# Issuing the four rotary exchange transfers from POOL instead of from SyncE

### What is the reference?

```python
xn = layernorm(x)
q, k, v = xn @ Wq.T + bq, xn @ Wk.T + bk, xn @ Wv.T + bv     # split in 16 heads
q, k = q * cos + rotate_half(q) * sin, k * cos + rotate_half(k) * sin
s = softmax(q @ k.T / 8) @ v  ->  @ Wo.T + bo
# gated feed-forward on quantized grids (act_qdq: 16 bit, lpbq_dequant: 4 bit, blocks of 32)
up, gate = act_qdq(x @ w_up.T), act_qdq(x @ w_gate.T)
g = silu(act_qdq(act_qdq(gate * sigmoid(gate)) * up) @ w_down.T)
y = x + s * g
```

### Which lines change?

The four exchange transfers are issued by POOL (`nc.gpsimd`), directly ahead of the squares of the same task, and no longer by SyncE. The wait for the add of the task before moves with them. Beside attention the exchange stood at the same step offset (5) in SyncE's program as the squares do in POOL's.

```diff
-    def sp_rotate(q):
-        SY.wait_ge(a_kb, q + 1)
+    def pl_rotate(q):
+        PL.wait_ge(a_kb, q + 1)
         if q >= 1:
-            SY.wait_ge(p_add, q)
+            PL.wait_ge(p_add, q)
         for r in range(4):
-            SY.dma_start(T2B[32 * r:32 * r + 32, :], KB[32 * (r ^ 1):32 * (r ^ 1) + 32, :]).then_inc(ld_rot, 16)
+            PL.dma_start(T2B[32 * r:32 * r + 32, :], KB[32 * (r ^ 1):32 * (r ^ 1) + 32, :]).then_inc(ld_rot, 16)

     def pl_sq_t1(q):
         g = TASKS[q][3]
-        PL.wait_ge(a_kb, q + 1)
+        pl_rotate(q)
         if q >= 1:
             PL.wait_ge(pe_nrm, q)
-            PL.wait_ge(p_add, q)
         PL.tensor_tensor(SQB, KB, KB, ALU.mult).then_inc(p_sq, 1)
...
     # sp_front
-                if q is not None:
-                    sp_rotate(q)
...
     # sp_attn
-            if n - 5 in STEP_TASK:
-                sp_rotate(STEP_TASK[n - 5])
```

### What did one profiled run look like?

How to read it: one execution, slowest core, us unless ns; L and a number is a source line. 1 busy time by engine, 2 the same in 40 slices (tenths; PEclk the granted TensorE clock), 3 DMA queues, 4 the chain that set the end, 5 groups by cost and what they waited for, 6 DMA issues and landing times.

```text
span 2129.2 us, 40848 instructions; the slowest of 8 cores (2098.9 to 2129.2 us)
## 1 busy us (share of the span) xinstructions
PE 1789.0 (84%) x10688; PEld 666.4 (31%) x10688; DVE 1384.8 (65%) x2112; ACT 1386.8 (65%) x1603; POOL 900.2 (42%) x728
## 2 busy tenths in 40 slices
PE   4877868999999999999999998987667566659998
PEld 2333322333333333333333332232222222224443
DVE  5656667667767757888888888656556455413444
ACT  2332337888788878888988998897668667710011
POOL 2666551345667565556655654544344300000000
PEclk9898988999999999999999999998879888879999
DMA  5444432455556656776677677657887798874785
GB/s 140 117 126 111 123 107 63 142 142 154 153 147 169 164 126 167 199 206 189 183 204 210 180 187 216 170 129 217 225 212 210 170 259 205 225 180 118 188 226 166
DMA packets 284993, 363.20 MB, mean 171 GB/s; under 512 B 115938, under 2 KB 193762, under 8 KB 284642
## 3 DMA queue, kind: packets, MB, share of 16 engines
q1 hardware_dynamic: 283186, 357.67, 63.1%
q10 hardware_dynamic: 1584, 2.92, 0.5%
HBM read 211.33 MB, written 136.45 MB: 163 GB/s over the span
## 4 chain that ended last, share of the span: by engine, by line
PE 42%; DMA 18%; DVE 11%; POOL 9%; SPq 7%; issue 7%; ACT 4%; ACTq 1%; DVEq 0%; POOLq 0%
PE JJ L820 10%; PE OO L804 10%; PE SC L1261 8%; DMA rr_scr<-rc 6%; DMA arena<-arena 6%; PE SC L781 5%; PE JJ L429 4%; DMA arena<-rr_scr 3%; SPq L456 3%; ACT arena L876 3%; POOL arena L471 2%; DMA arena<-ug_scr 2%; POOL arena L389 2%; PE SC L655 2%; DVE arena L357 1%
## 5 line engine op out<-in xcount | busy, mean ns | idle before, releaser
L876 ACT ACTIVATE arena<-SC,nbias 128x1024 bf16<-128x1024 f32 x1024 | 1089.8, 1122 | 262.3 <-PE SC L783 248.7
L804 PE MATMUL OO<-arena 64*128 64x512 bf16 x4096 | 636.9, 394 | 117.0 <-DVE arena L886 111.2
L781 PE MATMUL SC<-arena 64*128 64x512 bf16 x1024 | 397.6, 390 | 85.7 <-ACT arena L876 74.9
L820 PE MATMUL JJ<-arena 128*128 128x512 bf16 x1536 | 403.6, 386 | 2.5 <-ACT arena L855 1.4
L783 PE MATMUL SC<-arena 64*128 64x512 bf16 x1024 | 401.2, 394 | 0.0
L804 PEld LDWEIGHTS OO<-arena 64*128 64x128 bf16 x4096 | 187.8, 97 | 354.9 <-issue 261.9
L471 POOL TENSOR_TENSOR arena<-arena 128x512 bf16<-128x512 bf16 x96 | 120.0, 1250 | 259.1 <-DMA arena<-arena 250.7
L429 PE MATMUL JJ<-arena 128*128 128x512 bf16 x768 | 206.2, 399 | 10.9 <-ACT arena L603 10.9
L781 PEld LDWEIGHTS SC<-arena 64*128 64x128 bf16 x1024 | 97.8, 96 | 371.9 <-issue 316.4
L1014 POOL TENSOR_TENSOR arena<-arena 64x512 bf16<-64x512 f32 x64 | 90.3, 1411 | 276.7 <-DMA arena<-rr_scr 261.6
L820 PEld LDWEIGHTS JJ<-arena 128*128 128x128 bf16 x1536 | 119.7, 98 | 236.0 <-issue 146.9
(11 more groups left out here) (108 smaller groups left out, 2028.0 us busy)
## 6 DMA issues: line engine op xcount, KB each, us to landing
ug_scr<-arena SPq DMA_DIRECT2D x192, 256.0 KB, 5.2
arena<-ug_scr SPq DMA_DIRECT2D x96, 512.0 KB, 6.9
t_scr<-arena SPq DMA_DIRECT2D x96, 512.0 KB, 8.9
arena<-wug SPq DMA_DIRECT2D x48, 512.0 KB, 6.2
arena<-t_scr SPq DMA_DIRECT2D x48, 512.0 KB, 7.1
arena<-t_scr SPq DMA_DIRECT2D x16, 1536.0 KB, 11.0
arena<-tab SPq DMA_DIRECT2D x56, 256.0 KB, 4.6
arena<-arena SPq DMA_DIRECT2D x384, 32.0 KB, 3.2
```

Of the source, the lines that this page charges most:

```text
L781: PE.matmul(sc[:, 0:512], kk[0:64, hd, s * 128:(s + 1) * 128], qd[0:64, :], start=True, stop=True, tile_position=(0, 0))
L804: mm = PE.matmul(acc, vt[r:r + 64, ch, 64 * hd:64 * hd + 128], pt[r:r + 64, u * 512:(u + 1) * 512], start=(s == 0 and u == 0), stop=(s == ...
L820: mm = PE.matmul(J0, WB[w % 2][:, c, :], xq[:, c, g * 512:(g + 1) * 512], start=(c == 0), stop=(c == NC - 1))
L876: AC.activation(P[n % 4], SC[n % 2], AF.Exp, bias=nbias[:, h % 4:h % 4 + 1], scale=0.125).then_inc(a_exp, 1)
```

### What were the times without the change?

| | before |
|---|---|
| median of 3 runs | 2141.47 us (2126.91 to 2143.95) |
| profiled execution, its own time | 2130.22 us |
| its span on the slowest core | 2129.2 us |
| spans of the eight cores | 2098.9 to 2129.2 us |
| busy PE / DVE / ACT / POOL | 84% / 65% / 65% / 42% |
| granted TensorE clock, slowest core | 0.938 |

### Did it help?

The kernel now needs 4.5% more time.

The changed kernel takes 2234.39 us (median of 4 runs, 2229.0 to 2235.76) against 2142.71 us of the kernel before beside it: ratio 1.0449, 95% interval 1.0389 to 1.0509, slower by about 92 us. Some executions of any kernel here run slower, with the cores of one die at a lower granted clock; ratios, intervals and mean spans leave those out, so an experiment's rest on 2 to 4 of its 4 to 6 runs.

A forecast was written before the change was run, and what follows sets the result against it. Transfer chain and POOL together were taken to set the first stage's period, TensorE the limit beside attention. 2141 + 40 (first stage) + 20 (beside attention) - 15 (SyncE freed) = 2186 us, 8 times in 10 between 2135 and 2260 us.

The forecast's parts named there:

- What an issue costs on POOL: On POOL, ahead of the squares: each issue at least SyncE's median of 0.59 us, four serially 2.4 us a task.
- The first stage, 24 tasks at 1.7 us, +40 us: Projection stage: squares and first product end about 1.0 us late, V copy adds 0.6 to 0.8; +40 us in all.
- the ring: First stage: key activation, exchange and POOL's work in a cycle; transfer chain and POOL together set its 7.4 us period.
- Beside attention, +20 us from late squares at the norm matmul: TensorE meets its wait for squares more often: +1.4 us in a fifth of the 72 tasks, +20 us.
- SyncE freed, -15 us: Late DMA-heavy stretch: SyncE, rid of the issues, hands on reciprocals and row broadcasts sooner; 15 us credited.
- The strongest way to the other side: POOL's transfers skip SyncE's 512 KB loads, landing waits shrink, late chain speeds up: about 2110 us; faster by over 1%: 0.12.

### Why the prediction had the direction right and missed the size

The forecast was 2186 us in 2135 to 2260; measured were 2234 us. The range held the time, but the forecast loss of 45 us is less than half of the measured 92. Step by step:

- **What an issue costs on POOL.** It was taken as at least SyncE's 0.59 us, so 2.4 us a task. Measured were 0.50 us each, 2.0 us a task, plus about 0.35 us more idle ahead of them: 2.35 us. The sum is right, though made up otherwise.
- **The first stage, 24 tasks at 1.7 us, +40 us.** Measured +30 us, 1.3 us a task. But the path was another one: the forecast had POOL's own sequence set the pace. In the trace POOL lost its wait for landings (50 us before, 8 after, mean of the cores) and still was busy for only 58, 75 and 60 of each 100 us (core 0, the first 300 us), while TensorE's idle ahead of the norm matmuls in this stage rose from 28 to 48 us. Which link of the ring (squares, norm matmul, next KB) sets the pace now, no run separated.
- **Beside attention, +20 us from late squares at the norm matmul.** This is the step that failed: attention became 61 us longer. The wait was named rightly, but priced at 1.4 us in a fifth of 72 tasks. Measured, the norm matmul's idle time rose from 15 to 86 us on the mean of the cores; on core 0, waits of over 1 us rose from 7 to 24. The error was to price each task by itself, as if squares that come 2.4 us late delayed nothing but their own norm matmul. POOL's queue is one line of exchange, squares, weight products and output scaling, each with waits for others in it; 2.35 us more per task delays all that stand behind. On core 0 the squares began 2.1 us after their operand KB was written before and 5.2 us after it now, 3.1 us later and not 2.35 (means of the 72 tasks). Two runs show that it is the queue: with the exchange back on SyncE and needless work of about the same length on POOL ahead of the squares, the kernel took 1.044 times the time of before, as the change did (1.045); with the issues moved behind the squares it still took 1.038, though the norm wait had fallen to 36 us.
- **What had no term at all: the clock.** Before, the granted clock in the middle of attention was 0.96; after it, with TensorE stopping more often at the norm matmul, 0.93. Time at 1.2 GHz in attention rose from 161 to 213 us, and the same matmuls kept TensorE busy 22 us longer. The Trainium skill (TensorE: Matmul & The Clock Gate, "Part 1: The HAM clock gate") says that the array has a full and a half rate, set by how busy TensorE has lately been; the trace agrees in the two levels, 2.4 and 1.2 GHz (granted shares of 1.0 and 0.5), and in that more idle time and more of the lower level come together. No run changed the clock alone.
- **SyncE freed, -15 us.** Not shown. The run that left the issues on SyncE and loaded POOL alone had the same ratio as the change; it delayed POOL by some 20 us more in all, so a few us of relief can hide in it. The last 128 steps, where DMA is busiest, were shorter, 169 us against 176, but there neither kernel has a task to exchange, and the two runs with needless work on POOL and all issues on SyncE had 175 and 170 us there: this is no gain that the change can be credited with. The forecast also put most of the 60 us that these issues had on the end-setting chain into the first stage; in the trace it is 23 of 61 us, the rest lies beside attention.
- **The strongest way to the other side**, that POOL's transfers overtake SyncE's large loads and land sooner, did not come: they landed after 3.2 to 3.6 us (medians of the cores), SyncE's after 2.6 to 3.2 us. POOL's idle time ahead of the product that needs the landing did shrink, from 234 to 172 us on the mean of the cores, but against these 62 us stand 194 us of issues.

The main cause of the outcome: 384 issues of 0.5 us each put 194 us into POOL's in-order queue, ahead of work that TensorE waits for. Halving them (two transfers of each four by POOL, two by SyncE) halved the loss, 49 instead of 92 us on the mean of the cores; loading POOL with about as much needless work ahead of the squares (220 us), with SyncE issuing, made all of it (ratio 1.044, 95 us by the means); the same work behind each task's add, where it delays neither that task's squares nor its exchange, 60 us. The last two differ by the place of the work and little in its length, so more than half of the loss is POOL's time as such, wherever it stands, and the rest its place ahead of the squares. The intervals of these two ratios (1.016 to 1.045 against 1.038 to 1.050) overlap, so this last split rests on the mean spans of two executions each (2219 and 2229 us, 2175 and 2177 us) against the kernel before timed beside each (2129 and 2116 us). What remains open is how much of the 61 us beside attention each door of POOL's lateness would make alone (squares, weights, output scaling): when the norm wait was taken away, others grew in its place, and no run separated these.

### What carries over to other kernels?

An issue is work of the engine that makes it: here 0.50 us of POOL each. SyncE's share of the chain that ended last (3% for this line) looked like something to win, but POOL paid the issues in its own order, in front of what others wait for; look for the slack of the first consumer behind it, and count how often it is already used up (here nine waits of 16.7 us in all). When one engine's queue serves several paths in order, don't price a delay task by task: a small needless operation put into the old kernel at the same place measures it at once. And a wait that vanishes when its cause is moved is only evidence if the time goes with it.

### What was not expected of the hardware?

- An issue of a 32 KB transfer from POOL takes 496 ns at the minimum and in the median and 891 ns at most over 384 of them on the slowest core (1052 ns at most on any); SyncE's took 512, 590 and 2616 ns on its slowest core. The Trainium skill (SBUF — State Buffer, "A bandwidth-pool intuition that's wrong (but worth ruling out)") warns that a transfer issued from GpSimd waits for its descriptors while VectorE holds the shared port, so that one of about 620 ns takes about 3100 ns beside a VectorE copy. POOL's issues show no such growth, with VectorE 63% busy; whether VectorE's operations here hold that port, no run shows.
- A steady addition of 2.35 us to each of one engine's 96 tasks cost 0.96 us of kernel time per task on the mean (92 us / 96), though that engine was only 42% busy before.
